# Graph network kernel: the node sum of the first edge stage one step later, and accumulators cleared in pieces

**Trace summary.** One profiled execution on the slowest core, in us unless ns is written; L12 is line 12 of the kernel. 1 busy time (PEld: TensorE's weight loads), 2 busy tenths in 40 slices (PEclk: granted clock), 3 DMA queues, 4 the chain that ended last, 5 costly groups with the idle time before them and its releaser, 6 DMA issues. The chain is left out here.

```text
span 5619.7 us, 114995 instructions
## 1 busy us (share of the span) xinstructions
PE 4197.5 (75%) x23584; PEld 2792.4 (50%) x23585; DVE 4310.2 (77%) x9579; ACT 2714.3 (48%) x11147; POOL 3890.9 (69%) x3918
## 2 busy tenths in 40 slices
PE   2444444547988888888889877777777769998998
PEld 1333333336877777777777542232322234454554
DVE  7677777766877777777778458888888759888888
ACT  3111111115767666776776332222222238878777
POOL 2777777776777666766765227777777748878777
PEclk9777777767999999999999559999999969989889
DMA  8333333333332323232325023333333440000000
GB/s 306 117 118 114 114 118 110 121 86 98 97 91 86 90 87 89 87 91 86 91 86 59 32 66 106 108 107 108 108 108 107 96 40 5 5 4 5 4 4 5
DMA packets 272810, 471.55 MB, mean 84 GB/s; under 512 B 94696, under 2 KB 177755, under 8 KB 272299
## 3 DMA queue, kind: packets, MB, share of 16 engines
q0 software_dynamic: 115840, 243.64, 16.6%
q1 hardware_dynamic: 144454, 187.72, 11.1%
q10 hardware_dynamic: 12004, 34.83, 1.5%
HBM read 373.68 MB, written 92.28 MB: 83 GB/s over the span
## 5 line engine op out<-in xcount | busy, mean ns | idle before, releaser
L1061 POOL DMA_INDIRECT e_u<-u_table,e_rec x928 | 952.9, 1027 | 512.6 <-DVE e_v L1244 258.1
L1659 PE MATMUL m_p_q<-m_q,m_onehot 128*128 128x512 f32 x1856 | 886.1, 624 | 335.6 <-DVE m_onehot L1683 319.9
L1627 POOL DMA_INDIRECT m_q<-x_table,m_rec x928 | 892.4, 962 | 312.5 <-issue 268.8
L702 POOL DMA_INDIRECT records<-b_stage,b_islot x832 | 858.7, 1032 | 316.8 <-issue 207.6
L1659 PEld LDWEIGHTS m_p_q<-m_q,m_onehot 128*128 128x128 f32 x1856 | 350.5, 198 | 870.5 <-issue 839.4
L1977 ACT ACTIVATE f_prod<-f_p_u,f_agg 128x64 f32<-128x64 f32 x3136 | 681.4, 383 | 177.7 <-PE f_p_u L1888 161.4
L1643 ACT ACTIVATE m_q<-m_q,m_rec 128x160 f32<-128x160 f32 x928 | 321.2, 416 | 894.3 <-DMA m_q<-x_table,m_rec 894.3
L1703 DVE TENSOR_TENSOR mix_sum<-mix_sum,m_p_q 128x512 f32 x928 | 634.1, 683 | 142.5 <-DVE mix_sum L1703 104.5
L725 ACT COPY b_stage<-b_features 128x256 f32<-128x256 f32 x208 | 84.2, 405 | 963.5 <-DMA records<-b_stage,b_islot 917.3
L1201 ACT ACTIVATE e_h_t<-e_p_turn,gb 128x512 f32<-128x512 f32 x464 | 335.3, 773 | 399.9 <-PE e_p_turn L1108 399.8
L1888 PE MATMUL f_p_u<-f_w,f_x_t 64*128 64x512 f32 x784 | 477.9, 736 | 30.2 <-ACT f_prod L1977 27.8
(11 more groups left out here) (297 smaller groups left out, 9409.7 us busy)
## 6 DMA issues: line engine op xcount, KB each, us to landing
b_line_b<-edge_lines SPq DMA_DIRECT2D x52, 1024.0 KB
records<-b_pad_rec ACTq DMA_DIRECT2D x1, 33408.0 KB, 101.5
e_rec<-records SPq DMA_DIRECT2D x58, 576.0 KB, 3.5
m_rec<-records SPq DMA_DIRECT2D x58, 576.0 KB, 3.8
b_features<-in_edge_attr_dram SPq DMA_DIRECT2D x207, 128.0 KB
e_u<-u_table,e_rec POOLq DMA_INDIRECT x928
m_q<-x_table,m_rec POOLq DMA_INDIRECT x928
records<-b_stage,b_islot POOLq DMA_INDIRECT x832, 2.4
```

Of the source, the lines that this page charges most:

```text
L702: nc.gpsimd.indirect_dma_start(dram["rec"], bass.IndirectOffsetOnAxis(ap=islot[0:rows, r, j:j + 1], axis=0), stage[0:rows, r, j, :], None) ...
L1061: nc.gpsimd.indirect_dma_start(u[:, r, j, :], None, dram["u"], bass.IndirectOffsetOnAxis(ap=index[:, q, j, R_COL:R_COL + 1], axis=0)).then ...
L1627: nc.gpsimd.indirect_dma_start(q[:, r, j, 0:QROW], None, dram["x1"], bass.IndirectOffsetOnAxis(ap=index[:, g, j, R_COL:R_COL + 1], axis=0))\
L1659: nc.tensor.matmul(p_q[s.slot(SUMS) * T + j][:, :], onehot[:, s.slot(SUMS), j, :], q[:, r, j, Q_X:QEND], start=True, stop=True).then_inc(s ...
```

**Starting point.**

| | PE | VectorE | ScalarE | GpSimd |
|---|---|---|---|---|
| whole span, busy | 75% | 77% | 48% | 69% |
| first edge stage, 2400 to 2700 us, busy us of 300 | 264.56 | 234.10 | 209.12 | 209.10 |
| second edge stage, 3400 to 3800 us, busy us of 400 | 298.73 | 330.23 | 109.37 | 303.74 |

**Reference program.**

```python
# first layer, for each of two directions (row < col, row > col)
attn = _masked_softmax(logits, mask[:, None])
h = attn * concatenate([xn[col], edge_attr])      # per edge, 128 + 64
h = relu(_ln(h @ w1 + b1, g1, be1))               # 256 wide
h = relu(_ln(h @ w2 + b2, g2, be2))               # 128 wide
flow = segment_sum(where(mask, h, 0), row, n)     # sum over the edges of a node
# second layer
msgs = tensor product of node_features[col] with the edge's 4 attributes, and a linear part
agg  = segment_sum(msgs, row, n)
```

**Modification.** In the first edge stage the node sum moves from lag 11 to lag 12, the four adds behind it from 12 to 13, and both halves of the one-hot from 8 to 9. `h2` gets four places instead of two, so the scaling that writes it waits for the node sum of four steps before. The clear of `flow_sum` becomes four pieces, one after each of VectorE's steps 4 to 7. In the second edge stage `mix_sum` (49 blocks) is cleared by VectorE (24 blocks, two pieces) and by ScalarE (25 blocks, four pieces), one piece at each first step. The wait for the clear moves to the first add; TensorE no longer waits for it.

```diff
-        h2 = sb("h2", [P, 2, T, D])
+        h2 = sb("h2", [P, RING, T, D])
...
-            pipeline(pool, STEPS, WINDOW, [(0, gather), (8, compare)])
+            pipeline(pool, STEPS, WINDOW, [(0, gather), (9, compare)])
...
-            pe.wait_ge(cleared, 1)
...
-                    last = nc.tensor.matmul(p_sum[:, j * D:(j + 1) * D], onehot[:, r, j, :], h2[:, h, j, :], start=True,
+                    last = nc.tensor.matmul(p_sum[:, j * D:(j + 1) * D], onehot[:, r, j, :], h2[:, r, j, :], start=True,
...
-            pipeline(pe, STEPS, WINDOW, [(4, turn_ea), (9, second_product), (11, node_sum), (7, turn_v),
+            pipeline(pe, STEPS, WINDOW, [(4, turn_ea), (9, second_product), (12, node_sum), (7, turn_v),
                                          (4, first_product)])
...
-            V.memset(acc[:, :, :], 0.0).then_inc(cleared, 1)
-            dve.wait_ge(cleared, 1)
+            PIECES = 4
+            piece = -(-BINS // PIECES)
+
+            def clear(s):
+                if s.trip is None and s.at < PIECES:
+                    V.memset(acc[:, s.at * piece:min((s.at + 1) * piece, BINS), :], 0.0).then_inc(cleared, 1)
...
-                if s.trip is not None or s.at >= 2:
-                    engine.wait_ge(summed, s.n(1, -1))
+                if s.trip is not None or s.at >= RING:
+                    engine.wait_ge(summed, s.n(1, 1 - RING))
...
             def add0(s):
                 place[0] = load_row(dve, tab_s[0:1, bass.ds(s.n(T), T)], T, BINS - 1)
+                if s.trip is None and s.at == 0:
+                    dve.wait_ge(cleared, PIECES)
...
             pipeline(dve, STEPS, WINDOW, [(11, invert2), (3, turn_span), (11, norm2), (6, variance1), (5, floor_span),
-                                          (12, add0), (11, shift2), (12, add1), (5, join), (12, add2), (7, invert1),
-                                          (8, compare), (12, add3), (11, relu2), (7, norm1)])
+                                          (13, add0), (11, shift2), (13, add1), (5, join), (13, add2), (7, invert1),
+                                          (9, compare), (13, add3), (11, relu2), (7, norm1), (4, clear)])
...
 # second edge stage, ScalarE
+            def clear(s):
+                if s.trip is None and s.at < 4:
+                    low = 4 * PIECE + s.at * PIECE
+                    high = NBLK if s.at == 3 else low + PIECE
+                    part = acc[:, low:high, :].rearrange("p b (r f) -> p (b r) f", f=P)
+                    nc.scalar.mul(part, iota_f[:, :].unsqueeze(1).to_broadcast([P, (high - low) * (QW // P), P]), 0.0)\
+                        .then_inc(cleared, 1)
+
-            pipeline(act, STEPS, WINDOW, [(0, scale)])
+            pipeline(act, STEPS, WINDOW, [(0, clear), (0, scale)])
...
 # second edge stage, VectorE
-            V.memset(acc[:, :, :], 0.0).then_inc(cleared, 1)
-            dve.wait_ge(cleared, 1)
+            def clear(s):
+                if s.trip is None and s.at < 2:
+                    V.memset(acc[:, s.at * PIECE * 2:(s.at + 1) * PIECE * 2, :], 0.0).then_inc(cleared, 1)
...
-            pipeline(dve, STEPS, WINDOW, [(4, add0), (2, spread)] + adds(1, 2) + [(2, compare)] + adds(3))
+            pipeline(dve, STEPS, WINDOW, [(4, add0), (0, clear), (2, spread)] + adds(1, 2) + [(2, compare)] + adds(3))
```

More of the change, by code:

```diff
@@ L1130, in node_sum @@
             def node_sum(s):
-                r, h = s.slot(RING), s.slot(2)
+                r = s.slot(RING)
                 engine.wait_ge(h2_ready, s.n(1, 1))
@@ L1285, in norm2 @@
                 engine.wait_ge(inv2_done, s.n(1, 1))
-                if s.trip is not None or s.at >= 2:
-                    engine.wait_ge(summed, s.n(1, -1))
+                if s.trip is not None or s.at >= RING:
+                    engine.wait_ge(summed, s.n(1, 1 - RING))
                 for j in range(T):
-                    last = V.scalar_tensor_tensor(out=h2[:, s.slot(2), j, :], in0=p_v2[s.slot(2)][:, j * D:(j + 1) * D],
+                    last = V.scalar_tensor_tensor(out=h2[:, s.slot(RING), j, :], in0=p_v2[s.slot(2)][:, j * D:(j + 1) * D],
                                                   scalar=inv[:, h, 1, j:j + 1], in1=rows[:, bass.ds(d * D + G2 * D, D)],
@@ L1296, in shift2 @@
                 engine.wait_ge(scaled2, s.n(1, 1))
-                V.tensor_tensor(h2[:, s.slot(2), :, :], h2[:, s.slot(2), :, :],
+                V.tensor_tensor(h2[:, s.slot(RING), :, :], h2[:, s.slot(RING), :, :],
                                 rows[:, bass.ds(d * D + BE2 * D, D)].unsqueeze(1).to_broadcast([P, T, D]), ALU.add)\
@@ L1302, in relu2 @@
                 engine.wait_ge(shifted2, s.n(1, 1))
-                V.tensor_scalar(h2[:, s.slot(2), :, :], h2[:, s.slot(2), :, :], 0.0, None, ALU.max).then_inc(h2_ready, 1)
+                V.tensor_scalar(h2[:, s.slot(RING), :, :], h2[:, s.slot(RING), :, :], 0.0, None, ALU.max).then_inc(h2_ready, 1)
             place = {}
@@ L1583, in phase_second_edges @@
         WINDOW = HOLD * LOT
+        PIECE = NBLK // 8
         rec = sb("rec", [P, WINDOW, T, RW])
@@ L1691, in add0 @@
                 place[0] = load_row(dve, tab_s[0:1, bass.ds(s.n(T), T)], T, NBLK - 1)
+                if s.trip is None and s.at == 0:
+                    dve.wait_ge(cleared, 2 + 4)
                 add(s, 0)
```

**Effect.** Run time went up by 1.3%.

The changed kernel took 5687.8 us (median of 9 runs, 5668.39 to 5711.32) against 5616.31 us of the kernel before (10 runs, 5588.66 to 5621.73): ratio 1.0132, 95% interval 1.0106 to 1.0157. It is 71 us slower. Its profiled execution took 5673.52 us (span 5671.8), 52 us over the profiled one of before.

The account below looks back on a forecast made before the run. Three loops of nearly 7.8 us were taken to bind the first edge stage's step: VectorE's work, TensorE's, and the ring. 37 - 40 + 19 = 16 us gained, loops erring to the gain: 5598 us, range 5555 to 5630.

Parts of the forecast that it names:

- the forecast's own worst case: First edge stage: late lots hold VectorE 3 us each, ring gives nothing back; 5617 + 87 - 19 = 5685 us, nearer 5640.
- The cost: First edge stage: GpSimd's later compare frees the record buffer later; lot 1.4 us late once in eight steps, 29 times, some 40 us.
- the ring: First edge stage: join needs the first product, TensorE's turn needs VectorE's last scaling; a loop of nearly 7.8 us a step.
- 37 us from the later node sum: First edge stage: node sum no longer waits for h2, turn of vn comes earlier; 0.16 us a step.
- The limit: First edge stage: the most a quicker TensorE can give back at VectorE's join, 0.24 us a step, 56 us over 232 steps.
- The clears: 19 us forecast: First edge stage: clear in pieces where VectorE waited, 9 us; second edge stage: half on ScalarE, first node sum earlier, 10 us.

**Why the prediction was wrong.**

Forecast were 5598 us and a gain of 16; measured were 5687.8 us and a loss of 71. The mechanism that made it slower had been named and was put into the sum, at 40 us of cost; of the gains set against it, 37 us did not come at all and 19 us came to 8. The stated range ended at 5630 us, though the forecast's own worst case stood at 5685.

**The main cause: a lot of records that lands too late.** Edge records are loaded in lots of four steps. VectorE needs eight steps of records at once, and the second lot of four is loaded only when GpSimd's half of the one-hot has been made for the steps that it overwrites. Before, the lot read for the forecast was issued 9.7 us ahead of its use and landed after 3.5 us. Made an ordinary step of 7.44 us later, it is issued 2.4 us ahead of the moment when VectorE is free to use it in a span read after the change. VectorE waits once in eight steps: 27 waits, 62.8 us in the stage, against one wait of 1.5 us before. With GpSimd's half of the one-hot put back alone the kernel took 5635.6 us (1.0018 of before, interval 0.9988 to 1.0049) and had one such wait; with that half alone made a step later, in the kernel before, it took 5726.25 us (1.0169). So it is enough for the loss, and without it the loss is gone. In the trace the lot takes 3.5 us from issue to landing, the median of the 14 landings recorded. The Trainium skill, DMA: Bandwidth & Descriptors, section "Anatomy of one DMA", puts a transfer issued by GpSimd at some 2.0 us fixed plus its bytes at 436 GB/s, which for these 576 KB would be 3.4 us, an estimate. This lot is issued by SyncE, and no run here shows the fixed part by itself.

**The cost was in the sum, too small.** Forecast were 29 waits of 1.4 us, 40 us; measured were 27 of 2.3 us on the mean. The 1.4 us came from one lot, which had 6.2 us to spare and was to come a step later; with the forecast's own step of 7.8 us it would have been 1.6, which is the median of the 27. The eleven longer waits, of 2.1 to 10.5 us, are for the most part not slower transfers: from the lot's issue to VectorE's start it is 3.8 to 4.2 us in 25 of the 27. There the lot is issued later, less than 2 us ahead of the moment when VectorE is free, and in the longest, ahead of the loop, some 6 us behind it. Before, that lead was not one number either: for the lots that refill the buffer it was 7.8 to 12.8 us, but for the one that was waited for. And a step later was not one length: GpSimd's next half came mostly 7.3 us later, but 8.6 to 12.9 us for every second lot of the loop, where the longer steps at the loop's end lie. The forecast's worst case of 5685 us, 3 us for each lot and nothing back from the ring, is near what came, but in part by luck: it held 87 us of waits where 61 more were measured, and 19 us from the clears where 8 came.

**The step that failed: 37 us from the later node sum.** The prediction held that a node sum a step later, freed from its wait for `h2`, would let TensorE begin the turn of `vn` (its transpose, ahead of the next step's first product) 0.2 us earlier, 0.16 us a step. It came no earlier: the ordinary step takes 7.44 us before and after. The node sum's wait was real, 0.64 us on the mean of the 59 read between 2200 and 2700 us, but behind it TensorE next needs `vn`, which VectorE finishes last in its step; the sum was over within 0.1 us of when the turn could begin. Two ordinary steps show it (start, duration), before:

```profile
2465.82 1.34 DVE L1265 TENSOR_SCALAR e_vn<-e_v,e_inv 128x256 f32<-128x256 f32 x4
...
2466.59 1.13 PE L1138 MATMUL e_p_sum<-e_h,e_onehot 128*128 128x128 f32 x8 [0.57 <-issue]
...
2467.56 1.04 PE L1108 MATMUL e_p_turn<-ident,e_vn 128*128 128x128 f32 x8
```

and after:

```profile
2468.08 1.34 DVE L1269 TENSOR_SCALAR e_vn<-e_v,e_inv 128x256 f32<-128x256 f32 x4
2468.13 1.06 PE L1137 MATMUL e_p_sum<-e_h,e_onehot 128*128 128x128 f32 x8
...
2469.72 1.07 PE L1107 MATMUL e_p_turn<-ident,e_vn 128*128 128x128 f32 x8 [0.53 <-DVE e_vn L1269]
```

The turn begins 0.40 us behind the scaling's end before and 0.30 after. In the median of the ordinary steps (7.2 to 7.55 us) from 1520 to 2950 us it is 0.32 and 0.30 (106 and 102 steps): there was 0.02 us to gain. The step that the forecast was worked out from had 0.51, and was not a usual one. So the wait only changed its place, 28.9 us in 57 steps from 2200 to 2700 us now in front of the turn, where the trace before shows none. Inside the loop, the later node sum without a late lot leaves the mean step at 7.81 us, against 7.80 before and 7.81 with the clears alone.

**The limit was set too high.** Three loops of nearly one length bind the step: VectorE's own work, TensorE's, and the ring between them (scaling, turn, first product, join). The wait of the join (VectorE's step that takes the first product) for TensorE, 0.24 us a step, was taken for what VectorE could win back. When the scaling was moved ahead of VectorE's compare and rectifier, on the changed kernel with GpSimd's half put back, that wait went from most steps, and the step still took 7.37 us: VectorE's own work, in that order, is only 0.07 us shorter than the ring. The kernel took 5628.13 us (1.0004 of before, interval 0.9979 to 1.003), no gain that is clear of noise. A wait seen on one of several loops of nearly one length is not what its removal returns.

**The clears: 19 us forecast, some 8 measured in the stages.** The first join comes 8.1 us earlier after the first lot, near the 9 forecast. With the clears alone it is 7.8 us earlier, of which later steps lose some 2: the stage is 6.0 us shorter. In the second stage GpSimd's idle 10.2 us fell to 0.9 there, yet that stage is only 2.2 us shorter, and the whole kernel's 11 us by the medians (5611.32) are not clear of zero. In the changed kernel VectorE's first add waited 8.4 us for ScalarE's last piece, which stands behind ScalarE's work for the third step; the adds begin at nearly the same distance from the first gather as before (24.3 us against 26.0).

Together, in the first edge stage of the profiled pair: the first join comes 8.1 us earlier, from there to the last join it takes 66.7 us longer, of which 61.3 are more waiting for records, and from the last join to the last add 3.9 us longer, since the adds come a step later. That makes the 62.5 us. The medians differ by 71 us, the profiled pair by 52; the stages that the change does not touch vary by more than that. The last one took 1037 to 1079 us in six profiled executions, 1037 at a granted clock of 0.90, 1058 at 0.87 and 1079 at 0.85; why it differs is not shown.

**What to carry to other kernels.**

Before an instruction is moved a step later in a pipeline, list what its completion frees as well as who reads its output: here a half one-hot that nobody missed also released the buffer of a load, and that load had less than one step of slack left. Measure that slack in the trace, from the release to the next use less the landing, for every load and not for one, and compare the least of it with the step that is lost. A wait is worth removing only if the next wait behind it can end earlier; read on to what the waiting engine needs next, and hold the engine on the other side of the ring against its own list of work.

**What the runs showed of the hardware that was not expected.**

A wait of 1.4 to 1.8 us on VectorE cost more than itself where TensorE's granted clock fell behind it. With GpSimd's compare alone moved, TensorE had two idle gaps of 0.99 and 1.89 us in one step, and the granted clock then stood at 0.52 for 2 us and at 0.63 for the next 2, with the turns of `vn` at 1.91 us instead of 1.05; the step took 8.6 us. The length of such gaps did not settle it. In the changed kernel, behind the wait at 2478 us, TensorE had gaps of 0.61, 1.45 and 0.41 us, and the clock stayed at 1.00; behind the wait at 1959 us it had 0.57, 1.45 and 0.41 us, and the clock stood at 0.50 from 1968 to 1974 us, and the step took 9.3 us instead of 7.1. Of the 24 steps behind a span, the clock was under 0.9 on the mean of the step in 17 with the compare alone moved, in nine of the changed kernel and in none before. It did not always cost time: those 24 steps took 15 us more in the first and 2.4 us more in the second. The level of 0.50 is half of full speed; the Trainium skill, TensorE: Matmul & The Clock Gate, section "Part 1: The HAM clock gate", names two levels of the clock, 1.2 and 2.4 GHz, and these rows agree with the pair.

In the second edge stage one early gather on GpSimd took 3.79 us where the median is 0.95, beside ScalarE's and VectorE's clearing; the longest in the kernel before was 1.33 us. All four kernels with pieces have one of 3.3 us and more, and in all four it ends 1.2 us after VectorE's second piece of the clear. Beside VectorE's first piece, and beside the single clear of 21 us before, the gathers took 0.94 to 1.04 us each. The cause was not tried.
